# A first step of its own, and the weighted context's and folded matrix's low parts made and read by halves

**Profiler page.** The page is one execution under the profiler, slowest core; times in us unless marked ns, Lnnn a source line. Parts: engine busy times, 40 slices in busy tenths (PEclk is TensorE's granted clock), DMA queues, the critical chain, the costliest instruction groups (busy, mean ns, idle before and its releaser), DMA issues.

```text
span 1824.1 us, 29121 instructions
## 1 busy us (share of the span) xinstructions
PE 1768.9 (97%) x9586; PEld 1526.4 (84%) x9586; DVE 1475.0 (81%) x1979; ACT 1040.0 (57%) x1270; POOL 1206.5 (66%) x581
## 2 busy tenths in 40 slices
PE   4999999999999999999999889999999999999998
PEld 3888888888888888888888788999999999999987
DVE  6899999999999999999999976777777777777751
ACT  4888888888888888888888743222222222222110
POOL 3878787887878788787878736555555555555531
PEclk9999999999999999999999999999999999999999
DMA  6243333424233333424234354444444444444441
GB/s 156 61 104 79 83 88 89 92 75 106 72 86 92 85 89 84 98 74 105 74 84 124 107 174 150 162 162 162 161 161 159 159 160 158 158 161 161 147 140 49
DMA packets 294477, 213.78 MB, mean 117 GB/s; under 512 B 215008, under 2 KB 256480, under 8 KB 294432
## 3 DMA queue, kind: packets, MB, share of 16 engines
q1 hardware_dynamic: 280784, 189.60, 35.8%
q0 software_dynamic: 4608, 16.78, 3.3%
q10 hardware_dynamic: 9040, 6.82, 1.3%
HBM read 147.06 MB, written 70.25 MB: 119 GB/s over the span
## 4 chain that ended last, share of the span: by engine, by line
PE 82%; DVE 6%; issue 6%; POOL 3%; ACT 2%; DMA 0%; DVEq 0%; ACTq 0%; SPq 0%; POOLq 0%
PE ps L52 24%; PE ps L54 23%; PE ps L53 23%; PE ps L1442 6%; PE ps L1432 5%; DVE k_min L990 2%; DVE m_lo L1020 1%; POOL rstd_c L559 1%; ACT m_hi L714 1%; POOL o_blk L565 1%; POOL hT_lo L574 1%; ACT ek L681 0%; DMA ek<-in_L_xattn_Wkv 0%; DVE w_ra_lo L1030 0%; POOL xT_lo L569 0%
## 5 line engine op out<-in xcount | busy, mean ns | idle before, releaser
L544 POOL TENSOR_TENSOR eq<-eq,q_inv 128x1024 f32<-128x1024 f32 x128 | 242.4, 1900 | 161.2 <-DVE q_inv L986 161.2
L548 POOL TENSOR_TENSOR kT_lo<-kT,kT_hi 128x1024 fp32r<-128x1024 f32 x128 | 305.9, 2400 | 35.3 <-ACT kT_hi L663 32.0
L569 POOL TENSOR_TENSOR xT_lo<-work,xT_hi 128x1024 fp32r<-128x1024 f32 x31 | 74.0, 2388 | 290.6 <-ACT xT_hi L766 290.6
L52 PE MATMUL ps<-w_ra_hi,xT_hi 128*128 128x384 f32 (+1 forms) x768 | 251.0, 327 | 3.1 <-POOL xT_lo L569 1.6
L53 PE MATMUL ps<-w_ra_lo,xT_hi 128*128 128x384 f32 (+1 forms) x768 | 250.2, 326 | 0.0
L54 PE MATMUL ps<-w_ra_hi,xT_lo 128*128 128x384 f32 (+1 forms) x768 | 250.2, 326 | 0.0
L52 PE MATMUL ps<-w_b_hi,hT_hi 128*128 128x512 f32 x496 | 196.0, 395 | 0.0
L54 PE MATMUL ps<-w_b_hi,hT_lo 128*128 128x512 f32 x496 | 194.1, 391 | 0.0
L53 PE MATMUL ps<-w_b_lo,hT_hi 128*128 128x512 f32 x496 | 193.6, 390 | 0.0
L670 ACT ACTIVATE qh<-ps,k_inv 128x1024 fp32r<-128x1024 f32 x128 | 142.9, 1116 | 71.3 <-PE ps L1432 65.4
L559 POOL TENSOR_TENSOR rstd_c<-var_c,minus_half 128x32 f32<-128x32 f32 x32 | 173.5, 5422 | 10.2 <-DVE var_c L1056 10.2
(11 more groups left out here) (160 smaller groups left out, 4713.7 us busy)
## 6 DMA issues: line engine op xcount, KB each, us to landing
x_sb<-in_x SPq DMA_DIRECT2D x64, 512.0 KB, 4.5
ctx_sb<-in_ctx SPq DMA_DIRECT2D x32, 512.0 KB, 3.9
ctx_hi<-in_ctx POOLq DMA_DIRECT2D x32, 512.0 KB, 4.0
ctx_blk<-in_ctx SPq DMA_DIRECT2D x512, 32.0 KB, 2.3
attention_out<-o_sb SPq DMA_DIRECT2D x32, 512.0 KB, 2.7
o_sb<-attention_out SPq DMA_DIRECT2D x32, 512.0 KB, 4.8
x_turn<-x_blk SPq DMA_DIRECT2D x31, 512.0 KB, 2.6
work<-x_turn SPq DMA_DIRECT2D x124, 128.0 KB, 2.8
```

What stands on the lines that cost most here:

```text
L52: pe.matmul(out, stat_hi, mov_hi, start=first, stop=False)
L544: pool.tensor_tensor(v, v, per_row(q_inv[:, i, :], 2 * HEADS, DH), ALU.mult).then_inc(q_normed, 1)
L548: pool.tensor_tensor(kT_lo[:, i % 2, :, :], kT[:, i % 2, :, :], kT_hi[:, i % 2, :, :].bitcast(F32), ALU.subtract).then_inc(kT_lo_ready, 1)
```

**Timings so far.**

| what | value |
| --- | --- |
| time, median of 3 runs | 1824.46 us (1823.97 to 1826.51) |
| profiled execution | 1825.84 us, span 1824.1 us |
| TensorE matmul busy | 1768.9 us, 97% of the span |
| VectorE busy | 1475.0 us, 81% |
| GpSimd busy | 1206.5 us, 66% |
| ScalarE busy | 1040.0 us, 57% |
| a ScalarE copy of 128x1024 (kT, L658) | 1013 ns |
| granted TensorE clock, mean | 0.997 |

**Reference program.**

```python
def xattn(x, context, Wq, Wkv, Wout, b_out, g):            # x is layer-normalized first
    q = einsum('oc,bcn->bon', Wq, x)
    k, v = split(einsum('oc,bcn->bon', Wkv, context), 2, axis=1)
    q = softmax(split_heads(q), axis=-2) * DIM_HEAD ** -0.5
    k = softmax(split_heads(k), axis=-1)
    ctx = einsum('bhdn,bhen->bhde', k, split_heads(v))
    out = einsum('bhde,bhdn->bhen', ctx, q)
    out = einsum('oc,bcn->bon', Wout, out.reshape(b, h * e, n)) + b_out[None, :, None]
    return (out - mean(out, 1)) * rsqrt(var(out, 1) + 1e-05) * g

x = x + xattn(layernorm(x), ctx_4096, ...)
x = x + ffn(layernorm(x), A, B, Wr)     # 64 experts of rank 16, the best 16 of them mixed
```

**Patch.** The first step gets an order of its own on every engine, and another assignment of PSUM pairs; the two weights that it needs are waited for one after the other, and the first batch is normalized, split and read by halves of its columns. In every step the high part of the context is a ScalarE copy of the loaded context, where it was a second, converting DMA issued by GpSimd. The folded matrix's high and low parts are made by halves of its chunks (two chunks, each for both heads' rows) and TensorE waits for the second half ahead of the third chunk. The weighted context's low part is made by two halves of its columns, and the fold waits for each ahead of the chunks that read it. Step 1 makes z_lo after the first queries' maxima and shift.

```diff
+FIRST_PAIR = dict(Q0=2, K0=0, Q1=1, K1=2, Q2=0, K2=1, Q3=2, K3=0)
...
-        def slot(job):
-            return ps[:, PAIR[job]]
-
-        def flat(job):
-            return slot(job).rearrange("p a b -> p (a b)")
+        def pair(job, b=None):
+
+            return FIRST_PAIR[job] if isinstance(b, int) and b == 0 and job in FIRST_PAIR else PAIR[job]
+
+        def slot(job, b=None):
+            return ps[:, pair(job, b)]
+
+        def flat(job, b=None):
+            return slot(job, b).rearrange("p a b -> p (a b)")
 
...
             load_x(0, 0)
-            sp.dma_start(wq_raw, Wq.rearrange("(j p) c -> p j c", p=P)).then_inc(qk_loaded, 16)
-            sp.dma_start(wk_raw, Wkv[0:HD, :].rearrange("(j p) c -> p j c", p=P)).then_inc(qk_loaded, 16)
+            sp.dma_start(wq_raw, Wq.rearrange("(j p) c -> p j c", p=P)).then_inc(wq_loaded, 16)
+            sp.dma_start(wk_raw, Wkv[0:HD, :].rearrange("(j p) c -> p j c", p=P)).then_inc(wk_loaded, 16)
+            sp.wait_ge(x_loaded[0], 16)
...
-            def context_hi(b, p):
-                wait_for(pool, k_made, CH * (b - 1))
-                pool.dma_start(ctx_hi[p][:, :], context[b]).then_inc(ctx_hi_loaded[p], 16)
-
             def context_lo(b, p):
                 pool.wait_ge(ctx_loaded[p], 8 * (b - p) + 16)
-                pool.wait_ge(ctx_hi_loaded[p], 8 * (b - p) + 16)
+                pool.wait_ge(ctx_hi_ready, b + 1)
                 pool.tensor_tensor(ctx_lo[p][:, :], ctx_sb[p][:, :], ctx_hi[p][:, :].bitcast(F32),
                                    ALU.subtract).then_inc(ctx_lo_ready, 1)
...
                 if edge and s == FIRST_STEP:
                     rstd_x(0)
+                    pool.wait_ge(xn_lo_ready, 1)
                     context_lo(0, 0)
+                elif edge and s == 0:
+                    rstd_x(1)
+                    x_lo(1, 1)
+                    for i in range(2):
+                        norm_queries(0, 0, i)
+                    context_lo(1, 1)
+                    context_turned_lo(0)
+                    norm_queries(0, 0, 2)
                 else:
...
                     if X_:
                         rstd_x(s + 1)
-                        context_hi(s + 1, 1 - par)
...
+            def context_hi(b, p):
+                act.wait_ge(ctx_loaded[p], 8 * (b - p) + 16)
+                wait_for(act, k_made, CH * (b - 1))
+                act.copy(ctx_hi[p][:, :], ctx_sb[p][:, :]).then_inc(ctx_hi_ready, 1)
...
             def weighted_hi(b):
                 act.wait_ge(t_part, 4 * b + 4)
-                wait_for(act, m_made, b)
+                wait_for(act, m_made, 2 * b)
                 act.copy(t_hi[:, :], acc[:, 0]).then_inc(t_hi_ready, 1)
 
-            def folded_hi(b, h):
-                r = slice(h * DH, (h + 1) * DH)
-                act.wait_ge(m_made, b + 1)
+            def folded_hi(b, half):
+                jj = slice(2 * half, 2 * half + 2)
+                act.wait_ge(m_made, 2 * b + half + 1)
                 wait_for(act, o_part, 4 * b)
-                act.copy(m_hi[r, :, :], folded[r, :, h, :]).then_inc(m_hi_ready, 1)
+                for h in range(2):
+                    r = slice(h * DH, (h + 1) * DH)
+                    act.copy(m_hi[r, jj, :], folded[r, jj, h, :]).then_inc(m_hi_ready, 1)
 
...
+            def first_x():
+
+                act.wait_ge(shift_ready, 1)
+                for n, (normed, made) in enumerate(((half_normed, half_hi_ready), (xn_ready, xn_hi_ready))):
+                    c = slice(n * BANK, (n + 1) * BANK)
+                    act.activation(xn[:, c], x_sb[:, 0, c], ACT.Identity, bias=shift[:, 0:1],
+                                   scale=rstd[:, 0:1]).then_inc(normed, 1)
+                    act.wait_ge(normed, 1)
+                    act.copy(xn_hi[0][:, c], xn[:, c]).then_inc(made, 1)
+
+            def first_step():
+
+                exp_queries(0, 0, 0)
+                negate_mean(1)
+                shift_x(1)
+                norm_x(1, 1)
+                x_hi(1, 1)
+                exp_queries(0, 0, 1)
+                exp_keys(0, 0, 0)
+                exp_keys(0, 0, 1)
+                exp_queries(0, 0, 2)
+                context_hi(1, 1)
+                projection()
+                exp_keys(0, 0, 2)
+                context_turned_hi(0)
+                exp_queries(0, 0, 3)
+                exp_keys(0, 0, 3)
+
...
+                if edge and s == FIRST_STEP:
+                    negate_mean(0)
+                    shift_x(0)
+                    first_x()
+                    context_hi(0, 0)
+                    return
+                if edge and s == 0:
+                    first_step()
                     return
...
                     x_hi(s + 1, 1 - par)
                 if QT:
                     query_hi(s - 1, 1 - par, 2)
+                if X_:
+                    context_hi(s + 1, 1 - par)
...
+            def first_x_lo(n, hi_ready, lo_ready):
+                c = slice(n * BANK, (n + 1) * BANK)
+                dve.wait_ge(hi_ready, 1)
+                dve.tensor_tensor(xn_lo[0][:, c], xn[:, c], xn_hi[0][:, c].bitcast(F32), ALU.subtract).then_inc(lo_ready, 1)
+
             def weights():
 
                 dve.wait_ge(qk_turned, 1)
                 dve.tensor_copy(wq_hi[:, :], wqT).then_inc(qk_hi_ready, 1)
+                dve.wait_ge(qk_hi_ready, 1)
+                dve.tensor_tensor(wq_lo[:, :], wqT, wq_hi[:, :].bitcast(F32), ALU.subtract).then_inc(qk_lo_ready, 1)
+                first_x_lo(0, half_hi_ready, half_lo_ready)
+                dve.wait_ge(qk_turned, 2)
                 dve.tensor_scalar(wk_hi[:, :], wkT, -1.0, None, ALU.mult).then_inc(qk_hi_ready, 1)
                 dve.wait_ge(qk_hi_ready, 2)
-                dve.tensor_tensor(wq_lo[:, :], wqT, wq_hi[:, :].bitcast(F32), ALU.subtract).then_inc(qk_lo_ready, 1)
-                dve.wait_ge(xn_hi_ready, 1)
-                dve.tensor_tensor(xn_lo[0][:, :], xn[:, :], xn_hi[0][:, :].bitcast(F32),
-                                  ALU.subtract).then_inc(xn_lo_ready, 1)
                 dve.scalar_tensor_tensor(out=wk_lo[:, :], in0=wkT, scalar=-1.0, in1=wk_hi[:, :].bitcast(F32),
                                          op0=ALU.mult, op1=ALU.subtract).then_inc(qk_lo_ready, 1)
+                first_x_lo(1, xn_hi_ready, xn_lo_ready)
 
             def query_lo(b, p, j):
...
             def weighted_lo(b):
                 dve.wait_ge(t_hi_ready, b + 1)
-                dve.tensor_tensor(t_lo[:, :], acc[:, 0], t_hi[:, :].bitcast(F32), ALU.subtract).then_inc(t_lo_ready, 1)
-
-            def folded_lo(b, h):
-                r = slice(h * DH, (h + 1) * DH)
-                dve.wait_ge(m_hi_ready, 2 * b + h + 1)
-                dve.tensor_tensor(m_lo[r, :, :], folded[r, :, h, :], m_hi[r, :, :].bitcast(F32),
-                                  ALU.subtract).then_inc(m_lo_ready, 1)
+                for half in range(2):
+                    c = slice(2 * half * P, 2 * (half + 1) * P)
+                    dve.tensor_tensor(t_lo[:, c], acc[:, 0, c], t_hi[:, c].bitcast(F32),
+                                      ALU.subtract).then_inc(t_lo_ready, 1)
+
+            def folded_lo(b, half):
+                jj = slice(2 * half, 2 * half + 2)
+                for h in range(2):
+                    r = slice(h * DH, (h + 1) * DH)
+                    dve.wait_ge(m_hi_ready, 4 * b + 2 * half + h + 1)
+                    dve.tensor_tensor(m_lo[r, jj, :], folded[r, jj, h, :], m_hi[r, jj, :].bitcast(F32),
+                                      ALU.subtract).then_inc(m_lo_ready, 1)
 
...
                 weights()
                 stats_x(1, 1, 0)
+                max_queries(0, 0)
+                shift_queries(0, 0, 0)
                 stats_x(1, 1, 1)
                 mean_x(1)
-                for i in range(4):
-                    max_queries(0, i)
-                    shift_queries(0, 0, i)
-                    if i == 2:
-                        turn_context(0, 0)
-                        sum_queries(0, 0, 0)
-                        invert_sums(0, 0)
-                    if i == 3:
-                        sum_queries(0, 0, 1)
-                        invert_sums(0, 1)
-                    min_keys(0, 0, i)
+                max_queries(0, 1)
+                shift_queries(0, 0, 1)
+                min_keys(0, 0, 0)
+                sum_queries(0, 0, 0)
+                invert_sums(0, 0)
+                min_keys(0, 0, 1)
+                sum_queries(0, 0, 1)
+                invert_sums(0, 1)
+                max_queries(0, 2)
+                shift_queries(0, 0, 2)
+                turn_context(0, 0)
+                min_keys(0, 0, 2)
+                max_queries(0, 3)
+                shift_queries(0, 0, 3)
                 sum_queries(0, 0, 2)
                 invert_sums(0, 2)
+                min_keys(0, 0, 3)
 
             def step(s, par, edge):
                 if edge and s == BATCHES:
...
             def turn_weights():
                 pe.wait_ge(ident_ready, 1)
```

(76 more changed lines are left out.)

**Forecast.** The prediction took TensorE to bound the attention stage; from 1824.5 us it subtracted 15 for the loop's waits and 8 for the first step, giving 1801.5, stated as 1802 us, range 1794 to 1813.

**After the run.** The kernel now needs 0.86% less time.

| | before | after |
| --- | --- | --- |
| time, median | 1824.51 us (1823.97 to 1826.51, 4 runs) | 1808.89 us (1808.75 to 1809.9, 4 runs) |
| ratio | | 0.9914, 95% interval 0.9896 to 0.9931 |
| profiled execution, its span | 1825.84 us, 1824.1 us | 1808.81 us, 1807.0 us |
| first cast of the weighted context (t_hi), us of the span | 63.92 | 51.73 |
| last cast of the weighted context | 1047.84 | 1030.30 |

A step is taken here from the start of one t_hi cast on ScalarE to that of the next. The kernel is 15.6 us faster. By the spans it is 17.1 us: 12.19 us are there by the first weighted context and 5.35 us come in the 31 steps after it; what follows the last cast takes 776.3 us before and 776.7 us after.

The account below looks back on a forecast made before the run.

Parts of the forecast that it names:

- The first step: Start of the attention stage: loading weights apart, normalizing by halves and early x_lo bring the second step forward by 8 us.
- What bounds the kernel: Attention stage: TensorE bounds it, losing only two short waits per step, 0.29 us at the fold and 0.42 at the output.
- That a closed wait is a gained wait: Attention loop: 0.55 of the two waits' 0.71 us counted as gain over 27 steps, 15 us.
- The halving of the weighted context: Fold: the first half of t_lo is there at about 602.8, before TensorE asks, against 0.29 us lost.
- The halving of the folded matrix: Output: m_lo's first half ends near 606.85, so most of the second wait, 0.42 us, goes.
- ScalarE's copy of the context: Every step: a cost held against the change, about 1.0 us on ScalarE, which has idle time.
- More small operations: Every step: some 0.4 us more of VectorE's fixed costs, with little idle time on VectorE.
- The forecast's worst case: Attention steps: VectorE becomes the limit, each step loses 0.3 us, about 1829 us; slower was given 0.03.
- The mixture stage stays: Mixture stage: its time was to stay unchanged.

**Why the prediction held its range and missed its size.**

The measured time, 1808.89 us, lies 6.9 us above the predicted 1802. Two terms of the sum were mis-sized, in opposite directions: the loop was to give 15 us and gave 5.4 us, the first step 8 us and gave 12.2 us. That the time stayed inside the range of 1794 to 1813 us is in part luck: with only 8 us from the first step it would have been about 1813 us, the range's upper end.

**What bounds the kernel: right, with one wait overlooked.** TensorE limits the attention stage, and it lost 0.29 us ahead of the fold (the weighted context by the value and output weights) and 0.42 us ahead of the output (the folded matrix by the turned queries) in each step. Both waits closed. After the change the fold starts 0.24 us after the last matmul of the keys ahead of it and the output 0.24 us after that of the queries, the pace of products that wait for nothing. But the prediction took these for the only two. The trace of the kernel before has a third, 0.12 us ahead of the step's last queries, and it belongs to the chain that took the gain.

**That a closed wait is a gained wait: the step that failed.** The prediction counted 0.55 of the two waits' 0.71 us as gain, over 27 steps. The measured step got 0.16 us shorter. The main cause: behind the two waits lies a chain on other engines that the change doesn't shorten and in one place lengthens. The third keys and the last queries of a step use the same pair of PSUM banks, so the queries can only be written when the keys' minimum (VectorE, 1.22 us) and exponential (ScalarE, 1.11 us and a sum) have read it. From the keys' end to the queries that is 2.55 us, before the change and after it. The fold and a turned query, which TensorE does meanwhile, let it go on after 2.18 us where nothing holds it. Before the change the 0.29 us ahead of the fold were spent inside this time; after it TensorE comes to the last queries earlier and stands there 0.37 us, against 0.12. The chain goes on through the folded matrix's high part and a turned query's high and low parts to the bank pair of the last keys, where TensorE now waits another 0.24 us, and 0.11 us went to a wait ahead of the second part of the weighted context, for GpSimd's low part of the turned keys. So 0.60 of the 0.71 us came back. (The step gained a little more than the rest, since without a wait the output's second product follows the first after 0.23 us for 0.34.) With the minimum of the third keys cut to half its columns, 0.53 us shorter, the step went from 31.48 to 30.95 us and the time to 1791.45 us. The same cut at the first keys' minimum left 31.48 us and 1808.2 us. So it is this chain, not VectorE's load, that holds the step.

The Trainium skill, page "Perfetto Trace Analysis", section "Optimization Strategy", says that the same gap coming back on the engine that should be saturated can mean that there isn't enough SBUF or PSUM for the next tile. The trace agrees: the gap of 0.37 us repeats in the loop at the job that needs the third keys' pair.

**The halving of the weighted context: a gain of nothing.** It was to take away the 0.29 us ahead of the fold. With it undone, and all else as changed, the fold waited 0.33 us again, the last queries waited 0.05 us instead of 0.37, and the kernel took 1808.26 us (ratio 0.9911, 0.9894 to 0.9927, against 0.9914 for the whole change). The 31 steps took 978.88 us without it and 978.57 with it.

**The halving of the folded matrix: right in kind, at most half in size.** With it undone the output waited 0.54 us a step and the 31 steps took 986.44 us in place of 978.57, 7.9 us. That is 0.25 us a step; the rest of the wait came back ahead of the last keys and of the weighted context's second part. The last queries were 0.38 us late in that run too. The halving seems to make the last keys' wait itself: ScalarE takes 1.53 us for the high part's four pieces, where two took 1.17 us, ahead of the turned query's parts that release the last keys' pair. These 0.36 us are more than the 0.24 us of the wait. No run took them alone.

**Slower steps with both halvings undone: in large part a product of those runs.** With both halvings undone the steps were 31.74 us long, 0.10 us more than before the change, 2.8 us in 31 steps. ScalarE's copy of the context, which the prediction held against the change, isn't the reason: with the DMA put back the steps stayed at 31.74 us. The folded matrix's low part began 0.10 us after its high part, where it was 0.03 us, in every run in which the operation that makes it raises its counter by two. The changed kernel raises it by one and has 0.03 us. That is 0.07 us a step, an estimated 2.2 of the 2.8 us; the rest lies ahead of the output, and its cause stays open. So the 2.8 us aren't shown to be a loss of the change, and the 7.9 us of the folded matrix hold a like part that its halving didn't earn. Against the kernel before, the loop gained 5.4 us, as far as these runs show by the folded matrix's halving alone.

**More small operations: foreseen, and harmless on VectorE.** VectorE's pieces of the weighted context take 0.76 us for 0.69, those of the folded matrix 1.78 for 1.41. Work taken off VectorE away from the chain gained nothing, so this load as such costs nothing here. The forecast's worst case, VectorE as the limit of the step and about 1829 us, didn't come; its own figures, 0.3 us in each of 31 steps less the 8 us of the first step, give about 1826 us. The pieces that may have cost time are ScalarE's, in the chain.

**The first step: right in kind, too small.** It was to bring the second step forward by 8 us, an estimate without a sum. TensorE's first product, the first queries, starts at 9.32 us of the span for 14.39, 5.1 us earlier: 3.9 us because it waits for one weight (5.2 us) and not for both (9.1 us), 1.2 us because the wait for the first batch's low part, now made by halves, is 2.2 us for 3.3. The first queries of the second step start at 31.19 us for 43.32: the other 7.1 us come from the order between, where TensorE no longer waits 5.3 us for the second batch's low part. The first weighted context is cast 12.2 us earlier, and with both halvings undone still 11.7 us. The parts are read from the two traces; no run took the first step's edits one by one.

**The mixture stage stays: right.** From the last cast of the weighted context to the end it took 776.3 us before and 776.7 after.

**What to carry to other kernels.**

A wait on the limiting engine is worth its length only if the next job's release comes earlier too: before counting it, follow the next few jobs of that engine to what frees their buffers, and count the gain only up to the first of them that would then wait. A short shortening at the right link of that chain (half a microsecond of a minimum) was worth more here than all the splitting around it, 16.5 us of the steps for 5.4, and a control that saves the same work at another place tells a chain from a load. A run that undoes a part of a change should leave the counters' steps as they were, or it measures those too. In an unrolled start, compare when the second step's first job can begin, rather than adding up some of the waits.

**What the runs showed of the hardware that was not expected.**

Splitting an operation in two was cheaper on VectorE than the durations of its pieces suggest: each piece of 256 columns took 0.42 us, as estimated, but the second began 0.34 us after the first, before that had ended, so the two took 0.76 us where one of 512 took 0.69 us. On ScalarE four pieces of the folded matrix's high part took 1.53 us where two took 1.17 us.

An operation that raises its counter by two began later behind the one that it waits for than an operation that raises it by one: 0.10 us for 0.03, the same in all loop steps between 150 and 950 us of each trace, and within a run only at the low part whose counter is raised by two. Why it is so isn't shown.
